# Two shared experts in one sequence ahead of the routed ones, in place of one ahead and one beside the final gathers

### What does this kernel compute?

```python
T, D, E, TOPK, I, SH = 2048, 512, 16, 4, 352, 2
scores = softmax(xt @ Wg.T)                      # xt: layer-normed x
topi = top4 within the 2 best groups of 4 experts
h = silu(xt @ W1[e].T) * (xt @ W3[e].T)          # per routed expert e
y = sum over the token's 4 experts of weight * (h @ W2[e].T)
z = silu(xt @ Ws1.T) * (xt @ Ws3.T) @ Ws2.T      # both shared experts: Ws1 is (SH*I, D)
out = x + y + z
```

### What does the change do?

`SharedExpert`, built twice with the semaphores handed on, becomes `SharedExperts`, which holds both experts' weights and runs 8 rounds in one sequence in `route_and_share`. Both experts' weights are loaded and split ahead of the layer norm, by ScalarE (high part) and GpSimd (low part). `routed_experts` no longer loads weights of a shared expert. The last stage has neither TensorE nor ScalarE work: it gathers, multiplies and adds, and stores 2 tiles at a time (8 stores) in place of 4 (4 stores).

```diff
-class SharedExpert:
+class SharedExperts:
     ROUNDS = T // G
-    HIDDEN = T // G * IC
+    PER_EXPERT = T // G * IC
+    UNITS = SH * PER_EXPERT
+    TILES = SH * NT
     BY_POOL = 2 * IC
...
-        pair = sb("pair", [P, 2, WC], F16)
+        pair = sb("pair", [P, SH, 2, WC], F16)
         halves = [(0, EW), (EW, WC)]
-        with nc.sbuf_tensor(f"{name}_raw", [P, WC], F32) as raw:
-            beside([(we_dram[expert, :, a:b], raw[:, a:b], (pair[:, 0, a:b], pair[:, 1, a:b])) for a, b in halves])
+        with nc.sbuf_tensor("sh_raw", [P, SH, WC], F32) as raw:
+            beside([(we_dram[E + x, :, a:b], raw[:, x, a:b], (pair[:, x, 0, a:b], pair[:, x, 1, a:b]))
+                    for x in range(SH) for a, b in halves])
...
-        hidden(0)
-        for g in range(self.ROUNDS):
-            if g + 1 < self.ROUNDS:
-                hidden(g + 1)
-            between(g)
-            self.wait_low(pe, g * IC + IC - 1)
+        first_products(0)
+        for r in range(SH * self.ROUNDS):
+            if r + 1 < SH * self.ROUNDS:
+                first_products(r + 1)
+            between(r)
+            self.wait_low(pe, r * IC + IC - 1)
             for t in range(4):
-                n = 4 * g + t
+                n = 4 * r + t
                 if n >= 2:
-                    pe.wait_ge(self.added, self.tiles + n - 1)
+                    pe.wait_ge(self.added, n - 1)
...
-    def add(self, dve, x_sb, tile):
-        dve.wait_ge(self.y_done, self.tiles + tile + 1)
-        self.nc.vector.tensor_tensor(x_sb[:, tile, :], self.yp[:, tile % 2, :], x_sb[:, tile, :],
+    def add(self, dve, x_sb, n):
+        dve.wait_ge(self.y_done, n + 1)
+        if n >= NT:
+            dve.wait_ge(self.added, n - NT + 1)
+        self.nc.vector.tensor_tensor(x_sb[:, n % NT, :], self.yp[:, n % 2, :], x_sb[:, n % NT, :],
                                      ALU.add).then_inc(self.added, 1)
...
-            for g in range(1, shared.ROUNDS):
-                for n in range(g * IC + IC, min(g * IC + 2 * IC, shared.HIDDEN)):
+            for r in range(1, SH * shared.ROUNDS):
+                for n in range(r * IC + IC, min(r * IC + 2 * IC, shared.UNITS)):
                     shared.product(dve, nc.vector, n)
                     shared.low_part(dve, nc.vector, n)
-                for t in range(4 * g, 4 * g + 4):
-                    shared.add(dve, x_sb, t)
+                for n in range(4 * r, 4 * r + 4):
+                    shared.add(dve, x_sb, n)
...
-            for dram, raw, _pair in jobs:
-                pool.dma_start(raw, dram).then_inc(jobs_loaded, 16)
-            pool.wait_ge(jobs_loaded, 16 * len(jobs))
-            for n, (_dram, raw, pair) in enumerate(jobs):
-                nc.gpsimd.tensor_copy(pair[0], raw).then_inc(jobs_done, 1)
-                pool.wait_ge(jobs_done, n + 1)
-                nc.gpsimd.tensor_tensor(pair[1], raw, pair[0], ALU.subtract)
...
-        @block.tensor
-        def _(pe):
-            shared.tensor(pe)
-
-        @block.scalar
-        def _(act):
-            shared.scalar(act)
...
         @block.vector
         def _(dve):
-            def combine(count):
-
-                for m in order[:count]:
-                    t, k = fetches[m]
-                    dve.wait_ge(fetched[m % RING], 16 * (m // RING + 1))
-                    nc.vector.scalar_tensor_tensor(x_sb[:, t, :], yg[:, m % RING, :], route["weight"][:, t, k:k + 1],
-                                                   x_sb[:, t, :], ALU.mult, ALU.add).then_inc(used, 1)
-                    dve.wait_ge(used, m + 1)
-                del order[:count]
-
-            order = list(range(len(fetches)))
-            for g in range(shared.ROUNDS + 1):
-
-                for n in range(g * IC, min(g * IC + IC, shared.HIDDEN)):
-                    shared.product(dve, nc.vector, n)
-                    combine(2)
-                    shared.low_part(dve, nc.vector, n)
-                    combine(2)
-                if g >= 1:
-                    for t in range(4 * g - 4, 4 * g):
-                        dve.wait_ge(used, len(fetches) - len(order))
-                        shared.add(dve, x_sb, t)
-                        dve.wait_ge(shared.added, shared.tiles + t + 1)
-                        combine(1)
-            combine(len(order))
+            for m, (t, k) in enumerate(fetches):
+                dve.wait_ge(fetched[m % RING], 16 * (m // RING + 1))
+                if k:
+                    dve.wait_ge(used, m)
+                nc.vector.scalar_tensor_tensor(x_sb[:, t, :], yg[:, m % RING, :], route["weight"][:, t, k:k + 1],
+                                               x_sb[:, t, :], ALU.mult, ALU.add).then_inc(used, 1)
 
         @block.sync
         def _(sp):
-            for t in range(0, NT, 4):
-                sp.wait_ge(used, TOPK * (t + 4))
-                sp.wait_ge(shared.added, shared.tiles + t + 4)
-                sp.dma_start(out_dram[t:t + 4].rearrange("t p d -> p t d"), x_sb[:, t:t + 4, :]).then_inc(stored, 16)
-            sp.wait_ge(stored, 16 * (NT // 4))
+            for t in range(0, NT, 2):
+                sp.wait_ge(used, TOPK * (t + 2))
+                sp.dma_start(out_dram[t:t + 2].rearrange("t p d -> p t d"), x_sb[:, t:t + 2, :]).then_inc(stored, 16)
+            sp.wait_ge(stored, 16 * (NT // 2))
```

More of the change, by code:

```diff
@@ L1094, in _, with __init__ @@
                 sp.wait_ge(w_stored[k], 16 * (WP // 2 * B))
-class SharedExpert:
+class SharedExperts:
     ROUNDS = T // G
-    HIDDEN = T // G * IC
+    PER_EXPERT = T // G * IC
+    UNITS = SH * PER_EXPERT
+    TILES = SH * NT
     BY_POOL = 2 * IC
[L1104 to L1110, removed]
-        pair = sb("pair", [P, 2, WC], F16)
-        halves = [(0, EW), (EW, WC)]
-        with nc.sbuf_tensor(f"{name}_raw", [P, WC], F32) as raw:
-            beside([(we_dram[expert, :, a:b], raw[:, a:b], (pair[:, 0, a:b], pair[:, 1, a:b])) for a, b in halves])
-        self.up = pair[:, :, 0:EW].rearrange("p h (c j i) -> p h c j i", c=DC, j=2)
-        self.down = pair[:, :, EW:WC].rearrange("p h (c d) -> p h c d", c=IC)
+    def __init__(self, nc, ctx, xn, we_dram, beside):
+        self.nc, self.xn = nc, xn
+        sb = lambda n, s, d: ctx.enter_context(nc.sbuf_tensor(f"sh_{n}", s, d))
+        pb = lambda n, s, d: ctx.enter_context(nc.psum_tensor(f"sh_{n}", s, d))
+        sem = lambda n: ctx.enter_context(nc.semaphore(f"sh_{n}"))
+        pair = sb("pair", [P, SH, 2, WC], F16)
+        halves = [(0, EW), (EW, WC)]
+        with nc.sbuf_tensor("sh_raw", [P, SH, WC], F32) as raw:
+            beside([(we_dram[E + x, :, a:b], raw[:, x, a:b], (pair[:, x, 0, a:b], pair[:, x, 1, a:b]))
+                    for x in range(SH) for a, b in halves])
+        self.up = pair[:, :, :, 0:EW].rearrange("p x h (c j i) -> p x h c j i", c=DC, j=2)
+        self.down = pair[:, :, :, EW:WC].rearrange("p x h (c d) -> p x h c d", c=IC)
         self.gate = sb("gate", [P, 2, G], F32)
@@ L1122, in __init__ @@
         self.yp = pb("yp", [P, 2, D], F32)
[L1123 to L1131, removed]
+        self.ab_done, self.lin_done, self.h_high, self.y_done, self.added = (
+            sem("ab_done"), sem("lin_done"), sem("h_high"), sem("y_done"), sem("added"))
@@ L1133, in wait_product @@
+        self.pool_product, self.pool_low, self.dve_product, self.dve_low = (
+            sem("pool_product"), sem("pool_low"), sem("dve_product"), sem("dve_low"))
     def wait_product(self, engine, n):
-        if n < self.by_pool:
+        if n < self.BY_POOL:
             engine.wait_ge(self.pool_product, n + 1)
         else:
-            engine.wait_ge(self.dve_product, self.units + n + 1 - self.BY_POOL)
+            engine.wait_ge(self.dve_product, n + 1 - self.BY_POOL)
     def wait_low(self, engine, n):
-        if n < self.by_pool:
+        if n < self.BY_POOL:
@@ L1143, in wait_low, with tensor, first_products @@
             engine.wait_ge(self.pool_low, n + 1)
         else:
-            engine.wait_ge(self.dve_low, self.units + n + 1 - self.BY_POOL)
-    def tensor(self, pe, between=lambda g: None):
+            engine.wait_ge(self.dve_low, n + 1 - self.BY_POOL)
+    def tensor(self, pe, between=lambda r: None):
         nc = self.nc
-        if self.turn == 0:
-            pe.sem_inc(self.lin_done, 2)
-        def hidden(g):
+        pe.sem_inc(self.lin_done, 2)
+        def first_products(r):
+            x, g = r // self.ROUNDS, r % self.ROUNDS
@@ L1153, in hidden @@
             for c in range(IC):
-                n, rows = g * IC + c, I_ROWS[c]
-                pe.wait_ge(self.lin_done, self.units + n + 1)
+                n, rows = r * IC + c, I_ROWS[c]
+                pe.wait_ge(self.lin_done, n + 1)
                 for j in range(2):
                     last = split_product(nc, self.ab[0:rows, n % 2, j, :],
-                                         lambda a, d: self.up[:, a, d, j, c * P:c * P + rows],
```

(60 more changed lines are left out.)

### Where does the old version spend its time?

One profiled execution on the slowest core, in us unless ns is written; L12 is line 12 of the kernel. 1 busy time (PEld: TensorE's weight loads), 2 busy tenths in 40 slices (PEclk: granted clock), 3 DMA queues, 4 the chain that ended last, 5 costly groups with the idle time before them and its releaser, 6 DMA issues. The chain is left out here.

```text
span 2017.1 us, 28977 instructions
## 1 busy us (share of the span) xinstructions
PE 1511.4 (75%) x9512; PEld 688.5 (34%) x9521; DVE 1059.6 (53%) x1809; ACT 695.1 (34%) x1187; POOL 575.2 (29%) x464
## 2 busy tenths in 40 slices
PE   1778787874366767667677774851799999999997
PEld 1344444442011112111111112420356666666543
DVE  6343434346387776777776617730233333333376
ACT  4322221212226666666766775300111111111121
POOL 3000000002434554554552341475020000000264
PEclk9789898987558888899998876875899999999999
DMA  4252525151423464545634541043355654565365
GB/s 167 73 168 65 175 53 187 47 193 36 108 52 111 146 181 125 171 132 154 185 103 142 164 156 46 1 186 148 132 144 173 181 176 142 169 192 167 105 188 183
DMA packets 212442, 273.45 MB, mean 136 GB/s; under 512 B 91984, under 2 KB 159120, under 8 KB 210064
## 3 DMA queue, kind: packets, MB, share of 16 engines
q1 hardware_dynamic: 188880, 181.68, 31.6%
q0 software_dynamic: 12832, 71.44, 10.0%
q10 hardware_dynamic: 10656, 19.40, 2.5%
HBM read 132.29 MB, written 120.06 MB: 125 GB/s over the span
## 5 line engine op out<-in xcount | busy, mean ns | idle before, releaser
L805 DVE TENSOR_REDUCE ca_mx<-ca_sc 128x1 f32<-128x512 f32 x512 | 332.1, 679 | 169.0 <-PE ca_sc L725 166.7
L77 PE MATMUL re_ab<-re_w,re_xt 128*128 x1800 | 296.2, 315 | 16.6 <-DMA re_w<-we_pairs 11.0
L938 ACT ACTIVATE ca_pt<-ca_st 128x512 f32<-128x512 f32 x512 | 275.0, 590 | 39.8 <-PE ca_st L737 39.1
L737 PE MATMUL ca_st<-ca_qs,ca_ks 49*128 49x512 f16 x512 | 110.0, 426 | 153.1 <-ACT ca_pt L938 152.9
L77 PEld LDWEIGHTS re_ab<-re_w,re_xt 128*128 128x128 f16 x1800 | 173.6, 98 | 114.6 <-issue 19.2
L1003 POOL TENSOR_TENSOR ca_wpair<-ca_wraw,ca_wpair 128x704 f16<-128x704 f32 (+1 forms) x96 | 149.6, 1563 | 66.4 <-ACT ca_wpair L895 66.4
L750 PE MATMUL ca_pv<-ca_pt,ca_va 128*32 128x512 f32 x1024 | 165.6, 711 | 0.9 <-DVE ca_turned L818 0.6
L77 PE MATMUL re_yp<-re_w,re_ht 128*128 (+1 forms) x666 | 156.0, 379 | 0.0
L737 PEld LDWEIGHTS ca_st<-ca_qs,ca_ks 49*128 49x128 f16 x512 | 25.3, 94 | 350.5 <-ACT ca_pt L938 287.9
L725 PE MATMUL ca_sc<-ca_ks,ca_qs 48*128 48x512 f16 x512 | 113.6, 440 | 39.9 <-DVE ca_mx L805 20.6
L77 PE MATMUL sh_yp<-sh_pair,sh_ht 128*128 128x512 f16 (+1 forms) x288 | 75.1, 418 | 76.9 <-DVE x_sb L1208 70.4
(11 more groups left out here) (235 smaller groups left out, 2417.3 us busy)
## 6 DMA issues: line engine op xcount, KB each, us to landing
re_w<-we_pairs POOLq DMA_DIRECT2D x16, 2176.0 KB, 9.2
ca_wraw<-in_we SPq DMA_DIRECT2D x64, 352.0 KB, 3.7
we_pairs<-ca_wpair SPq DMA_DIRECT2D x64, 352.0 KB, 2.9
slot_rows<-sa_zeros SPq DMA_DIRECT2D x12, 1792.0 KB, 16.0
slot_outs<-re_ys ACTq DMA_DIRECT2D x74, 256.0 KB, 2.0
ca_wraw<-in_we SPq DMA_DIRECT2D x32, 384.0 KB, 4.6
we_pairs<-ca_wpair SPq DMA_DIRECT2D x32, 384.0 KB, 2.9
sa_scratch<-sa_qk SPq DMA_DIRECT2D x16, 512.0 KB, 4.5
```

The source lines that it names most:

```text
L77: last = nc.tensor.matmul(out, lhs(a, c), rhs(b, c), start=(c == 0 and n == 0), stop=(c == chunks - 1 and n == len(PRODUCTS) - 1))
L737: nc.tensor.matmul(st[:, (2 * n + a) % RING, :], ks[rows, b % SLOTS, pair, kt * P:(kt + 1) * P], qs[rows, b % SLOTS, pair, :], start=True, ...
L805: nc.vector.reduce_max(mx[:, qd // 4, qd % 4, 2 * a + jj:2 * a + jj + 1], sc[:, (2 * n + a) % RING, :], AX.X).then_inc(maxed, 1)
L938: nc.scalar.activation(pt[:, (4 * qd + k) % 8, :], st[:, (2 * n + a) % RING, :], ACT.Exp, scale=SCALE).then_inc(exp_done, 1)
```

### How fast was the old version?

| | us |
|---|---|
| median of 3 runs | 2015.53 (2009.76 to 2024.84) |
| profiled execution, its time | 2018.65 |
| profiled execution, its span | 2017.1 |
| TensorE busy | 1511.4 (75%) |
| VectorE busy | 1059.6 (53%) |
| ScalarE busy | 695.1 (34%) |
| GpSimd busy | 575.2 (29%) |

### Did it help?

Run time went up by 3.9%.

The kernel after the change took 2094.53 us in the median of 10 runs (2090.34 to 2098.86), beside 2015.4 us before (10 runs): 1.0387 times as long, with a 95% interval of 1.0367 to 1.0407. That is 79 us more; the forecast was 2090 us in a range of 2072 to 2106. The profiled execution of the new kernel has a span of 2090.5 us.

A forecast was written before the change was run, and what follows sets the result against it. TensorE's second expert was taken to be unhidden in front, and the last stage bound by issuing 64 gathers. Sum: 2015.5 + 94 + 8 - 5 - 22 = 2090.5 us; predicted 2090 us, between 2072 and 2106.

The forecast's parts named there:

- the other two terms: Ahead of the layer norm 8 us added for the second expert's weights; at the routed stage's start 5 us back.
- The rounds in front, 94 us forecast: Ahead of the routed experts: the second shared expert's 432 matmuls at 0.218 us find nothing to hide behind, adding 94 us.
- The gap of the scatters stays: During the row scatters: TensorE's 54.12 us standstill remains, as engines wait in program order and the first four rounds' order is unchanged.
- The prediction's strongest case against itself: Second expert's matmuls fill the 54 us scatter gap, and gathers alone run at 1.1 us each, another 14 us: 2022 us.
- The layer norm, 8 us forecast: Ahead of the normalisation: loading and splitting a second expert's weights, with VectorE starting late beside GpSimd's subtraction, adds 8 us.
- The start of the routed stage, 5 us forecast: Routed stage's start: losing the load and split of the second expert's weights, where VectorE waited 8.46 us, returns 5 us.
- The last stage, 22 us forecast: Last stage: bound by issuing 64 gathers at 1.33 us, 84 us, plus 8 us: 92 in place of 115, 22 us back.

### Why was the prediction right, and the size and the reason that were off?

**The main cause, and the sum.** The kernel became 79 us slower (2015.4 to 2094.53 us) because the second shared expert's four rounds, 432 matmuls, moved from the last stage, where gathers hid behind them, to the routing stage, where nothing did. With these rounds left out of the new kernel it took 1998.07 us: they cost 96.5 us there. In the old last stage they and the gathers ran together in 114.7 us; with 56 of 64 gathers left out (all multiply-adds kept) it was still 111.8 us, and with the gathers alone, as in the new kernel, it is 95.0. The change gives up an overlap of about 77 us (96.5 less the 19.7 that the last stage gained), and the other two terms nearly cancel. The prediction said this with 94 and 22 us.

**The rounds in front, 94 us forecast.** They took 96.2 us by the stage's length. The forecast was 432 matmuls at 0.218 us. Behind the scatters the trace has 162 matmuls in 39 us before and 594 in 136 us after, 97 us for the added 432, at a granted clock of 0.97 of full speed, near the 2.4 GHz level; TensorE is busy for 94.3 of them, and the other 2.7 us are idle.

**The gap of the scatters stays.** The prediction took it that TensorE's stall of 54 us during the 64 row scatters would not be filled. It wasn't: in both kernels the 88 us from the first scatter hold 108 matmuls. But the reason that it gave, that the engines stand still in program order and the order isn't changed, was no explanation; this step came true without its reason. With 8 of the 64 scatters the same 88 us hold 391 matmuls; with all 64, but each issued only after the one two before it had landed, 392, and the kernel took 2024.69 us in place of 2094.53. So neither the order of the work nor scatters under way stop TensorE, VectorE and ScalarE, but 64 of them issued back to back. The 88 us weren't a fixed part of the stage. With paced scatters the old kernel took 1995.14 us, so the change then costs 29.6 us: some 47 of the 96 us of rounds fit beside the scatters (the routing stages are 157.3 and 206.5 us, 49 apart). The prediction's strongest case against itself, the gap filled by the second expert, is thus a real mechanism that needed one more edit. That its 2022 us lie near the 2024.69 is in part luck: it also counted on gathers of 1.1 us each, and they took 1.35.

How the burst stops the other engines isn't settled. The traces rule out two readings. First, unfinished scatters don't pile up. The first row here is the new kernel's last scatter, the second the busy share of the DMA engines from 1396 to 1404 us, a digit for each 0.2 us:

```profile
1397.79 0.96 POOL L1279 DMA_INDIRECT slot_rows<-fx_rows,fx_index  x1 [0.30 <-issue]
...
DMA  9001999200799400599800000000000000000000
```

Each of the last scatters moves its data in about 0.8 us, the DMA engines rest before the next, and all traffic ends at 1400.0 us, 2.4 us after the last scatter began. Over the whole burst a scatter's packets end 2.39 us after its start on average (3.2 at most), and with pacing 2.51 us. So about two are unfinished at a time in either kernel, and what the waiting changes is the pace (one every 1.62 us in place of 1.28) and GpSimd's pauses between; the edit also counts the scatters on two semaphores in place of one. These weren't taken apart.

Second, the engines don't lack instructions. This is all that the DMA queues of the new kernel carried from 1329 to 1423 us (queue, kind: packets, MB, share of 16 engines):

```profile
q0 software_dynamic: 4484, 14.70, 40.4%
```

No instruction packet is among it, and yet ScalarE, VectorE and TensorE go on at 1402 to 1408 us. With paced scatters there are five in 107 us (1320 to 1427), while TensorE goes on. The Trainium skill, "Runtime: NRT & Kernel Launch", section "Instruction fetch mechanics", says that each engine's sequencer fetches its instructions in 16 KiB blocks by a DMA queue of its own. The traces show two instruction queues, one with packets of that size (39, 0.64 MB over the whole kernel) and one with packets of 8 KB (35, 0.29 MB), and no block that came late in this stall.

What did come late are signals. The matmuls that end TensorE's three units of first products in the burst ended at 1327.92, 1333.11 and 1338.73 us; the new kernel's trace records their semaphore updates at 1328.39, 1345.40 and 1402.19, so 0.5, 12.3 and 63.5 us later, and ScalarE starts 0.02 to 0.03 us after each. With 8 scatters, or with paced ones, the updates recorded come within 0.02 us of the matmul. TensorE slows down too where it waits for no one: the nine matmuls into its last output tile before the silence start 1.4 to 2.8 us apart. Why a burst does this stays open.

**The layer norm, 8 us forecast.** It took 7.8 us more. VectorE's first three normalisations ended with GpSimd's subtractions for both experts, 9.57 us in place of 3.64; with only one expert's weights loaded and split, eight rounds kept, the stretch was back at 43.7 us from 51.5. The Trainium skill, "SBUF — State Buffer", section "Who interferes with whom", states that GpSimd and VectorE share a port pair, and that against a VectorE instruction in a two-port mode, which the kind used here (a tensor with per-row numbers) can enter, the one issued first holds the pair for its whole length while the other blocks. The trace agrees with blocking: GpSimd's subtractions end at 1243.55 us, VectorE's third normalisation at 1244.29. Whether VectorE ran in that mode no row shows.

**The start of the routed stage, 5 us forecast.** The stage is 6.2 us shorter, 460.9 to 454.6, and so it is in every run of this study without the load and split at its start (452.6 to 454.6) against every run with it (459.4 to 461.9). Which part of it, the load's traffic or GpSimd's work, gives it wasn't taken apart.

**The last stage, 22 us forecast.** It gave 19.7 us back, which with 2.3 us is the largest error of a term, just ahead of the 2.2 us of the rounds; both make the kernel slower than forecast. The prediction put a gather and its gap at 1.33 us with VectorE beside it; the 63 intervals from 1995.46 to 2082.69 us are 1.385 us each, 87.2 us in all where 84 were forecast. From the start of the last gather to the end it is 7.8 us, 8 forecast. Single intervals lie between 1.25 and 1.74 us; whether VectorE's multiply-adds or something else stretch them wasn't tested.

### What carries over to other kernels?

Moving work out of the last stage shortens it only down to what it hid: price both sides of the overlap alone (here 112 us for the expert and the multiply-adds without most gathers, 95 us for the gathers and multiply-adds without the expert, 115 together), and look for something to hide it behind where it goes. When every engine falls silent during a burst of GpSimd's indirect DMAs and wakes with their end, make each wait for the one two before it before judging where work should stand; here that gave 20 us to the old kernel and 70 us to the new one. Check by the DMA traffic whether transfers really pile up before calling it that: here they didn't.

### What did the hardware show that was not expected?

A burst of 64 indirect scatters of 256 KB each, issued every 1.28 us without waiting, stopped TensorE, ScalarE and VectorE for some 54 us, while DMA was 49% busy at 191 GB/s over the 88 us of the burst and had moved each scatter's data 2.4 us after its start. ScalarE stood still with its inputs ready, and the update of the semaphore that it waited for is recorded 63 us after the matmul that makes it. With each scatter waiting for the one two before, they ran at 158 GB/s over 107 us and TensorE was busy for 107.05 of 107.35 us. In the old last stage, where 8 buffers limit the gathers in flight and one is issued every 1.56 us, TensorE ran 432 matmuls beside 64 gathers, and leaving out 56 of them gave back only 2.9 us.
